# Keeping a Fourier layer's modes on the chip, on 128 partitions, between two passes of a two-layer kernel

**Profiler page.** How to read it: one execution, slowest core, us unless ns; L and a number is a source line. 1 busy time by engine, 2 the same in 40 slices (tenths; PEclk the granted TensorE clock), 3 DMA queues, 4 the chain that set the end, 5 groups by cost and what they waited for, 6 DMA issues and landing times.

```text
span 2082.7 us, 56521 instructions
## 1 busy us (share of the span) xinstructions
PE 1814.6 (87%) x23854; PEld 1395.4 (67%) x23854; DVE 1430.7 (69%) x2159; ACT 1147.3 (55%) x1877; POOL 282.2 (14%) x526
## 2 busy tenths in 40 slices
PE   5898998898199398788379999999999999999999
PEld 3555555555047376676367878878788787887887
DVE  5886887875346522232567888878788787887887
ACT  5765676664043211112356667766677666776665
POOL 0000000000001200000405014040130402304000
PEclk9999999999555599999689999999999999999999
DMA  8887887882975799995459888798887888878886
GB/s 307 310 297 260 284 292 263 288 293 91 195 92 87 199 246 261 271 242 160 152 161 329 309 285 295 306 329 315 289 294 295 319 315 296 296 291 319 307 320 242
DMA packets 210168, 546.79 MB, mean 263 GB/s; under 512 B 64323, under 2 KB 139587, under 8 KB 173635
## 3 DMA queue, kind: packets, MB, share of 16 engines
q1 hardware_dynamic: 150866, 458.18, 65.3%
q10 hardware_dynamic: 53680, 41.95, 7.8%
q0 software_dynamic: 5376, 43.07, 7.0%
HBM read 361.68 MB, written 148.96 MB: 245 GB/s over the span
## 4 chain that ended last, share of the span: by engine, by line
PE 43%; DMA 7%; DVE 1%; POOL 0%; issue 0%; ACT 0%; DVEq 0%; POOLq 0%
PE ps_y L1439 14%; PE ps_xt L1386 9%; PE ps_wave L1425 9%; DMA x_in<-in_x 7%; PE ps_col L1406 5%; PE ps_y L1429 5%; DVE by_channel L803 1%; DMA tile<-high_tile 0%; DVE low_tile L1329 0%; DMA planes_in<-planes 0%; POOL tile L1256 0%; PE ps_wave L1406 0%; POOL planes_in L1244 0%; DVE by_channel L804 0%; DVE y_out L1358 0%
## 5 line engine op out<-in xcount | busy, mean ns | idle before, releaser
L1288 ACT ACTIVATE x_turned<-ps_xt 128x512 f16<-128x512 f32 x512 | 305.6, 597 | 319.4 <-PE ps_xt L1386 319.4
L1439 PE MATMUL ps_y<-apply,x_turned 128*128 128x128 f16 x6144 | 427.2, 219 | 0.0
L1439 PEld LDWEIGHTS ps_y<-apply,x_turned 128*128 128x128 f16 x6144 | 376.6, 98 | 64.2
L1337 DVE TENSOR_TENSOR x_turned<-ps_xt,x_turned 128x512 f16<-128x512 f32 x512 | 351.6, 687 | 94.5 <-ACT x_turned L1288 94.5
L1358 DVE SCALAR_TENSOR_TENSOR y_out<-ps_y,relu 128x512 f32<-128x512 f32 x512 | 351.6, 687 | 19.9 <-PE ps_y L1439 1.1
L237 DVE TENSOR_TENSOR parts<-stage,parts 128x1024 f16<-128x1024 f32 x256 | 302.0, 1221 | 89.2 <-ACT parts L151 88.7
L1386 PE MATMUL ps_xt<-c_eye,x_in 128*128 128x128 f32 x2048 | 310.8, 274 | 11.1 <-DMA x_in<-in_x 11.1
L1298 ACT ACTIVATE relu<-ps_wave 128x512 f32<-128x512 f32 x512 | 303.4, 593 | 14.5 <-PE ps_wave L1425 14.5
L151 ACT ACTIVATE parts<-stage 128x1024 f16<-128x1024 f32 x256 | 254.4, 1049 | 45.5 <-issue 25.2
L314 PE MATMUL row_ps<-parts,c_rows_dft 128*64 128x512 f16 x1536 | 202.7, 390 | 71.4 <-DVE parts L237 62.0
L1329 DVE SCALAR_TENSOR_TENSOR low_tile<-ps_col,high_tile 128x512 f16<-128x512 f32 x248 | 171.1, 691 | 92.1 <-ACT high_tile L1281 92.1
(11 more groups left out here) (133 smaller groups left out, 1743.6 us busy)
## 6 DMA issues: line engine op xcount, KB each, us to landing
stage<-in_x SPq DMA_DIRECT2D x256, 512.0 KB, 5.0
x_in<-in_x SPq DMA_DIRECT2D x128, 1024.0 KB, 10.9
out_y<-y_out SPq DMA_DIRECT2D x128, 1024.0 KB, 6.9
fw_first<-in_fw SPq DMA_DIRECT2D x9, 2048.0 KB, 16.5
fw<-in_fw ACTq DMA_DIRECT2D x8, 2048.0 KB, 20.0
fw<-in_fw SPq DMA_DIRECT2D x8, 2048.0 KB, 18.0
fw_first<-in_fw ACTq DMA_DIRECT2D x7, 2048.0 KB, 20.6
tile<-high_tile POOLq DMA_DIRECT2D x48, 240.0 KB, 13.6
```

Source lines behind the costliest of these rows:

```text
L1288: nc.scalar.activation(turned[u % 2][:, 0, :, :], ps_turn[u % 2][:, :, :], ACT.Copy).then_inc(turn_high, 1)
L1337: nc.vector.tensor_tensor(v[:, 1, :, :], ps_turn[u % 2][:, :, :], v[:, 0, :, :], ALU.subtract).then_inc(turn_split, 1)
L1439: mm = nc.tensor.matmul(ps_y[u % 2][:, :, 2 * k:2 * k + 2], turned[u % 2][:, p, k, :], apply[:, bass.ds(b, 1), q, :, :].rearrange("p o c w ...
```

**Old kernel.**

| | before |
|---|---|
| time, median of 3 runs | 2086.52 us (2084.43 to 2096.21) |
| the profiled execution | 2084.49 us, span 2082.7 us |
| PE, DVE, ACT, POOL busy, share of the span | 87%, 69%, 55%, 14% |
| granted clock of PE | 0.93 mean; 0.50 from 560 to 697 us; 0.91 to 0.97 from 730 us to 930 us |
| 560 to 656 us (the products of layer 0) | PE busy 77.51 of 96.00 us, DVE 51.97, DMA 76 GB/s |
| 656 to 697 us (planes and second norm) | PE busy 22.23 of 41.00 us, DVE 35.44, DMA 150 GB/s |
| 730 to 930 us (layer 1's weights) | DMA share 0.91 to 1.06, 247 to 268 GB/s |
| pass 1, 100 to 480 us: ACT's split (L151) idle at the turn of an image | 25.2 us in 6 times |
| issues of layer 1's weights | 696.7, 712.7, 731.4, 747.9, ... 944.7 us: 14 intervals of 17.7 us in the mean |
| last store of modes in pass 1 | issued at 521.1 us; norm_0 begins at 526.25 us |
| GpSimd's subtraction in the second norm (L535, 6 times) | 1.14 to 4.35 us, DVE at work beside it |
| layer 0's planes: last store issued | 681.5 us; 2.0 to 11.4 us to landing, median 6.9 |

**Reference program.**

```python
def layer_0(v):                                    # v = group norm of x
    x_ft_trunc = rfftn(v, axes=(-3, -2))[..., :16, :16, :]
    out_ft[..., :16, :16, :] = einsum('bxyi,xyio->bxyo', x_ft_trunc, w)   # w differs from mode to mode
    return irfftn(out_ft) + v @ skip_kernel + skip_bias

def layer_1(v):                                    # v = group norm of layer 0's result
    a = rfft2(v)[:, :, :32, :32]
    out_ft[:, :, :32, :32] = complex_matmul(a, fw1)   # fw1, fw2: 64 x 64 x 32 x 32 x 2
    out_ft[:, :, N - 32:, :32] = complex_matmul(a, fw2)
    out = irfft2(out_ft)
    return relu(out @ W + b + out)

x = x + layer_0(_gn(x))
x = x + layer_1(_gn(x))
```

**Modification.** The eight images' modes are written by `pass_1` straight into `x1`, which has them in the layout of layer 1: the even rows of modes on partitions 0 to 63 and the odd rows on 64 to 127. The store to DRAM, the load back and the buffer `xm` are gone. `norm_0` works on `x1` in place: the pieces are half as many and have 128 partitions, with a block-diagonal weight `both` for the skip matrix; one bank of products is one pair of rows (an even and an odd one), taken with four copies where there were sixteen; sums, products and scalings of the second norm have 128 partitions and half the elements. The scaled input `mixed_in`, made before by 32 instructions of DVE of 256 elements, is made by 48 `tensor_tensor` of DVE and 16 of GpSimd, each of 128 elements on 64 partitions. GpSimd also copies `both` into `apply` for `pass_2`. Both slots of `fw1` and `fw2` are loaded within `norm_0`, where before it was the first alone. `pass_1` borrows `apply` for the two `columns_out`, for room.

```diff
-def pass_1(nc, B, x, modes_x, gram, rows_dft, cols_dft, eye):
+def pass_1(nc, B, x, modes, lent, gram, rows_dft, cols_dft, eye):
...
-        columns_out = [m.sb(f"columns_out{i}", [P, COLUMN_K, C]) for i in range(2)]
-        modes = m.sb("modes", [P, K1 // 2, 2 * K1])
+        columns_out = [lent[:, i * COLUMN_K * C:(i + 1) * COLUMN_K * C].rearrange("p (k c) -> p k c", c=C) for i in range(2)]
...
-        def modes_of(i):
-            return modes[:, :, :].rearrange("p (j i a) y -> p i a j y", i=2, a=COLUMN_K // 2)[:, i]
+        def modes_of(b, i, last):
+            image = modes[:, b:b + 1] if last else modes[:, bass.ds(b, 1), :, :, :]
+            return image.rearrange("p o (j i a) r y -> p i a (o j) (r y)", i=2, a=COLUMN_K // 2)[:, i]
...
-            def store_modes(b, last):
-                act.wait_ge(modes_taken, 2 * b + 4)
-                for q in range(2):
-                    dst = modes_x[b:b + 1] if last else modes_x[bass.ds(b, 1), :, :, :, :]
-                    act.dma_start(dst.rearrange("o c (k q) r y -> q c (o k) (r y)", q=2)[q],
-                                  modes[q * C:(q + 1) * C, :, :]).then_inc(modes_stored, 16)
...
-                        take_modes(b - 1)
-                if lag:
-                    store_modes(b - 1, False)
...
-            take_modes(B - 1)
-            store_modes(B - 1, True)
-            act.wait_ge(modes_stored, 32 * B + 1)
+            take_modes(B - 1, True)
...
+def norm_0(nc, B, gram, apply, planes_d, x1, fw, fw_first, fw_second, w):
...
-        xm = m.sb("x_modes", [P, B, K1, 2, K1])
...
         A = m.sb("A", [P, B, C])
+        both = m.sb("apply_both", [P, 2, B, 2, C], F16)
...
-        S = m.sb("S", [C, 2, K0, B, K0])
-        S_weighted, S_real = (x1[0:C, i * B // 2:(i + 1) * B // 2, :, :, :].rearrange("p b x r y -> p (b x r y)")
-                              .rearrange("p (r x b y) -> p r x b y", r=2, x=K0, b=B) for i in range(2))
-        cross_sum = m.sb("cross_sum", [C, B])
+        S = m.sb("S", [P, 2, KH, B, K0])
+        S_weighted = m.sb("S_weighted", [P, 2, KH, B, K0])
+        S_real = m.sb("S_real", [P, 2, KH, B, K0])
+        cross_sum = m.sb("cross_sum", [P, B])
...
-        xm_parts = [m.sb(f"xm_parts{i}", [C, 2, 512], F16) for i in range(2)]
+        xm_parts = [m.sb(f"xm_parts{i}", [P, 2, 512], F16) for i in range(2)]
...
-        PIECES = 4 * B
+        PIECES = 2 * B
 
         def piece(t):
-            b, q = divmod(t, 4)
-            return xm[0:C, b, :, :, :].rearrange("c x r y -> c (x r y)")[:, q * 512:(q + 1) * 512]
+            b, q = divmod(t, 2)
+            return x1[:, b, :, :, :].rearrange("p x r y -> p (x r y)")[:, q * 512:(q + 1) * 512]
...
+        def input_modes(d, r, q):
+            dst = mixed_in[d * C:(d + 1) * C, :, r, :].rearrange("p (k q y) b -> p q k y b", q=2, y=K0)[:, q]
+            src = x1[q * C:(q + 1) * C, :, 0:KH, r if d == 0 else 1 - r, 0:K0].rearrange("p b k y -> p k y b")
+            scale = (minus_rstd if (d, r) == (1, 0) else rstd)[q * C:(q + 1) * C, :]
+            return dst, src, scale
...
         def _(sp):
-            for b in range(B):
-                sp.dma_start(xm[0:C, b, :, :, :], modes_x[b]).then_inc(modes_landed, 16)
             for k in range(MODES // MC):
...
+            for f in range(2):
+                sp.dma_start(fw_slot(fw_second, f), fw_chunk(fw[f], f * (K1 - KC) * 2 * K1, 1)).then_inc(fw_landed, 16)
             sp.wait_ge(mix_ready, BANKS)
...
+            for d, other in ((0, 1), (1, 0)):
+                nc.gpsimd.memset(both[d * C:(d + 1) * C, :, :, other, :], 0.0).then_inc(both_zeroed, 1)
             for d, other in ((slice(0, C), 1), (slice(C, P), 0)):
                 nc.gpsimd.memset(apply[d, :, :, :, other], 0.0).then_inc(zeroed, 1)
+            pool.wait_ge(rstd_ready, 1)
+            for q in range(2):
+                dst, src, scale = input_modes(1, 1, q)
+                for k in range(KH):
+                    nc.gpsimd.tensor_tensor(dst[:, k], src[:, k], scale.unsqueeze(1).to_broadcast([C, K0, B]),
+                                            ALU.mult).then_inc(input_pool, 1)
             pool.wait_ge(zeroed, 2)
+            pool.wait_ge(both_ready, 4)
+            for d in range(2):
+                half = slice(d * C, (d + 1) * C)
+                for part in range(2):
+                    nc.gpsimd.tensor_copy(apply[half, :, part, :, d], both[half, part, :, d, :]).then_inc(apply_ready, 1)
+            pool.wait_ge(apply_ready, 4)
...
-            for b in range(B):
-                act.dma_start(xm[C:, b, 0:K0, :, :], modes_x[b, :, 0:K0]).then_inc(modes_landed, 16)
...
-                            nc.scalar.activation(x1[odd * C:(odd + 1) * C, b, :, :, :].rearrange("p x r y -> p x (r y)"),
-                                                 xm[0:C, b, odd::2, :, :].rearrange("p x r y -> p x (r y)"), ACT.Copy,
-                                                 scale=rstd[0:C, b:b + 1]).then_inc(x1_ready[1], 1)
+                        v = x1[:, b, :, :, :].rearrange("p x r y -> p (x r y)")
+                        nc.scalar.activation(v, v, ACT.Copy, scale=rstd[:, b:b + 1]).then_inc(x1_ready[1], 1)
                     break
...
             step(ins)
             step(nc.vector.tensor_reduce(sums[:, 1, :], scratch[:, :, :], AX.X, ALU.add))
             step(nc.vector.tensor_scalar(sums[:, 1, :], sums[:, 1, :], 1 / N / N, None, ALU.mult))
-            dve.wait_ge(modes_landed, 32 * B)
-            nc.vector.tensor_scalar(sums[:, 0, :], xm[:, :, 0, 0, 0], 1 / N, None, ALU.mult).then_inc(sums_ready, 1)
-            norm(0, P)
+            for d in range(2):
+                nc.vector.tensor_scalar(sums[d * C:(d + 1) * C, 0, :], x1[0:C, :, 0, 0, 0], 1 / N, None,
+                                        ALU.mult).then_inc(sums_ready, 1)
...
-            for b in range(B):
-                for d in range(2):
-                    rows = slice(d * C, (d + 1) * C)
-                    for r in range(2):
-                        src = xm[rows, b, 0:K0, r if d == 0 else 1 - r, 0:K0]
-                        dst = mixed_in[rows, :, r, b].rearrange("p (x y) -> p x y", x=K0)
-                        nc.vector.tensor_scalar(dst, src, rstd[rows, b:b + 1], -1.0 if (d, r) == (1, 0) else 1.0,
-                                                ALU.mult, ALU.mult)
+            dve.wait_ge(A_ready, 1)
...
+            dve.wait_ge(both_zeroed, 2)
+            halves = [slice(0, C), slice(C, P)]
+            for d, half in enumerate(halves):
+                ins = nc.vector.tensor_scalar(both[half, 0, :, d, :], A[half, :, :], 16.0, None, ALU.mult)
+                ins.then_inc(both_ready, 1)
+            dve.wait_ge(both_ready, 2)
+            for d, half in enumerate(halves):
+                nc.vector.scalar_tensor_tensor(out=both[half, 1, :, d, :], in0=A[half, :, :], scalar=16.0,
+                                               in1=both[half, 0, :, d, :], op0=ALU.mult,
+                                               op1=ALU.subtract).then_inc(both_ready, 1)
+            for d, r in ((0, 0), (0, 1), (1, 0)):
+                for q in range(2):
+                    dst, src, scale = input_modes(d, r, q)
+                    for k in range(KH):
+                        ins = nc.vector.tensor_tensor(dst[:, k], src[:, k], scale.unsqueeze(1).to_broadcast([C, K0, B]),
+                                                      ALU.mult)
+            step(ins)
+            dve.wait_ge(input_pool, K0)
             dve.wait_ge(const_ready, 1)
             step(nc.vector.tensor_scalar(const[:, :], ps_small[0:C, 64:64 + B], w["skip_bias"][:, 0:1], float(N),
                                          ALU.add, ALU.mult))
...
-                for odd in range(2):
-                    v = ps_mix[t % 2][odd * C:(odd + 1) * C, 0:MB * B].rearrange("p (k r b) -> p k r b", r=2, b=B)
-                    for r in range(2):
-                        for x0 in range(MB // K0):
-                            modes = v[:, x0 * K0 // 2:(x0 + 1) * K0 // 2, r, :].rearrange("p k b -> p b k")
-                            nc.vector.tensor_copy(S[:, r, t * MB // K0 + x0, :, odd::2], modes)
-                            ins = nc.vector.tensor_scalar(S_weighted[:, r, t * MB // K0 + x0, :, odd::2], modes, 2.0, None,
-                                                          ALU.mult)
+                for r in range(2):
+                    modes = ps_mix[t % 2][:, :, r, :].rearrange("p y b -> p b y")
+                    nc.vector.tensor_copy(S[:, r, t, :, :], modes)
+                    ins = nc.vector.tensor_scalar(S_weighted[:, r, t, :, :], modes, 2.0, None, ALU.mult)
                 ins.then_inc(mix_taken, 1)
...
             for b in range(B):
                 for r in range(2):
-                    ins = nc.vector.tensor_tensor(xm[0:C, b, 0:K0, r, 0:K0], xm[0:C, b, 0:K0, r, 0:K0],
+                    ins = nc.vector.tensor_tensor(x1[:, b, 0:KH, r, 0:K0], x1[:, b, 0:KH, r, 0:K0],
```

(130 more changed lines are left out.)

41 lines of the change are left out of this document (16 added, 25 removed).

**Predicted.** No engine is full around the change; waits between stages bound it. Gains of 22 (start of norm_0), 26 (products), 9 (second norm), 3 (layer 1's weights) and 7 us (pass 1) sum to 67 us: 2020 us, range 2002 to 2042.

**Effect.** Change in run time: -3.2%.

The changed kernel takes 2023.82 us (median of 4 runs, 2018.42 to 2027.07); the kernel before took 2091.36 us beside it (4 runs). The ratio is 0.9677, with a 95% interval of 0.9633 to 0.9721: faster by 3.2%. The profiled execution took 2027.07 us, with a span of 2025.2 us.

A forecast was written before the change was run, and what follows sets the result against it.

The forecast's parts named there:

- The round trip: Start of norm_0: without the modes' trip through DRAM, the 20.6 us wait and about 4.5 us of last store go.
- ACT's stops: Pass 1: the store stopped ACT for 4 us at each image's turn; 1 us counted seven times, 7 us gained.
- gain for the start of norm_0: Wait of 20.6 us and last store of about 4.5 us go, input costs about 2 us more: gain 22 us.
- Making the products' input: Start of norm_0: making mixed_in with 48 small DVE instructions and preparing `both` costs about 2 us more.
- worst case: GpSimd's 16 products contend with DVE's 48 at 4 us, mixed_in 50 us late, end near 2095 us; slower chance 0.02.
- The products: norm_0's products: with two sets of pieces a bank takes about 7.1 us, not 10.36; eight banks gain 26 us.
- its slot would land just in time: norm_0's products: conv keeps up with the shorter banks, its next slot landing just in time; the 26 us gain needs this.
- The second norm: End of norm_0: DVE and ACT chain some 16 us shorter, but planes' stores end the stage; gain 9 us.
- Layer 1's weights: mix_project: still bound by DMA at 17.7 us a load, one load fewer, first waits some 14 us; gain 3 us.

**Why the prediction was right in its sum, and where its steps were off.**

**The main cause.** The modes no longer go to DRAM and back, and the skip matrix is applied in half as many pieces, each on 128 partitions instead of 64. The first shows as 22.3 us less between the start of norm_0 and the zero mode (27.2 to 4.9 us) and part of the 11.7 us by which norm_0 starts earlier; the second as most of the 30.0 us by which the products are shorter. With the round trip alone put back, loading 4 MB where the kernel before loaded 6 MB, the kernel took 2047.66 us against 2025.96; with the pieces alone put back to 64 partitions it took 2039.50 us. These two account for 35.2 of the 63.1 us that separated the changed kernel (2025.96) from the one before (2089.06) on that chip. The rest was not isolated by runs of its own: by the traces it lies in the smaller load (10 us), in DVE's turn at each bank, and in the second norm.

**The round trip: right.** The prediction took the 20.6 us wait for the modes and 4.5 us for the last store as gained, and 7 us in pass 1 for ACT's stops: 32 us. The traces have 34.0 (11.7 + 22.3). With the round trip put back, norm_0 started 3.9 us later after the last copy of modes, and ACT's stops came back, 23.9 us in six times against 25.2 before. What these stops cost pass 1 is not shown to better than 2 to 7 us, as the start of norm_0 varies by 5.6 us among the executions without the store. The prediction's gain for the start of norm_0 was also added up short: 20.6 + 4.5 - 2 is 23.1, and it took 22.

**Making the products' input: the step that failed.** The prediction gave 2 us for 48 small instructions instead of 32 larger ones and for the new block-diagonal weight. It was 10.5: from the zero mode's sums to the first product 27.6 us instead of 17.1. The parts, after minus before: A's eight instructions 1.9 us (3.45 against 1.57 from the first one's start to the next step), the new weight 3.1 (before, the weight was made after the first product), the input itself 4.6 (16.2 against 11.6), and small instructions for the rest. The 4.6 us are of two kinds. Halving an instruction's elements from 256 to 128 brought its spacing only from 0.36 us to 0.29, or to 0.22 in the form with one factor, so 48 instructions at 0.29 us take 2.3 us more than 32 at 0.36. The other 2.3 us are the first eight of them, which took 0.58 us each as long as GpSimd worked. GpSimd's 16 products and four copies ran from 522.5 to 534.7 us, beside A, the new weight and these eight, and A took twice its time. No run took GpSimd's part away; that it is the cause rests on the same instructions in the same trace going from 0.58 to 0.29 us when it ended. The Trainium skill, page "SBUF — State Buffer", section "Who interferes with whom", says that a DVE instruction with two inputs in SBUF contends with a GpSimd instruction that reads SBUF; the trace agrees for A, which has two such inputs (3.42 us beside GpSimd, 1.66 us without). So the prediction's worst case named the right contention and put its price too high: it took 4 us for each of GpSimd's products, and they took 0.50 us each in the median.

**The products: right in mechanism, too small in size.** PE's order sets the bank, and with two pieces it is 6.44 us, not the 7.1 forecast. The 7.1 us are the durations added up (4 x 1.04 + 2 x 1.46), but the records of neighbours overlap: from start to start, eight modes take 0.97 us and a piece 1.39, which makes 6.66, and 16 modes in one go take 1.83 us instead of twice 0.97. In the kernel before, 0.8 us of each bank's 10.36 were PE's wait for DVE, which is gone. With four pieces put back, and DVE's four copies kept, the bank took 9.54 us, so of the 3.9 us that a bank became shorter, 3.1 us are the pieces and 0.8 us is what else changed in a bank, above all DVE's shorter turn. Against that stand two waits for conv, layer 0's weights, 1.84 and 1.28 us; the forecast that its slot would land just in time was a little too kind.

**The second norm: the direction right, the end of the stage partly for another reason.** The prediction had the chain of DVE and ACT shortened by 16 us, though half of the three times that it named (5.45, 9.16 and 9.35 us) is 12; ACT's scaling now ends 24.6 us behind the first plane, where it ended 39.0 behind, so 14.4 were gained. It had the planes' stores then end the stage about 30 us behind the products, a gain of 9 us. The stores do end it, but 34.0 us behind, a gain of 5.6, because layer 1's weights stand ahead of them. With 4 MB of these weights taken out of the stage, it ended 26.9 us behind the first plane. The Trainium skill, page "DMA: Bandwidth & Descriptors", section "Queues, rings and completion order", says that each DMA engine takes one queue's descriptors in ring order. The trace is in line with it: the planes, issued on SP's queue behind 8 MB of weights, landed after 10.5 us in the median, and after 9.2 with 4 MB ahead of them. Why they took only 6.9 before, with 4 MB ahead as well, is not shown.

**Layer 1's weights: the size right, what it meant wrong.** The prediction counted 3 us for the second slot of 4 MB, now loaded within norm_0, and nothing against it; mix_project did become 2.8 us shorter. Loading that slot late again made mix_project 8.0 us longer and the stretch from the first plane to the end of norm_0 7.0 us shorter, and the whole did not move (2025.26 against 2025.96 us). So this part of the change is neutral, and its cost was the missing term of the forecast for the second norm. After mix_project starts, DMA then rests for 12.5 us (2 GB/s) until a slot is free. As the slot is worth 8 us and the stage gained 2.8, something else made mix_project 4 to 5 us slower than before; no run shows what.

**What stays open.** The steps do not cancel. For the profiled pair the forecast's terms make 68.1 us and the trace 57.5: input -8.5, second norm -3.4, products +4.0, the zero mode +1.7, and pass_2 -4.4. The medians differ by 67.5 us beside each other, and by 63.1 in the second series. The prediction of 2020 us is 4 us from the median; that closeness is in part luck. Pass_2, whose code did not change, took 4.4 us longer in the profiled execution, and 1088 to 1096 us in the other executions of changed kernels against 1085.7 in the one of before; no run isolates this.

**What to carry to other kernels.**

Ask of each buffer that goes through DRAM whether its reader can take the layout that the writer has; here the wait at the stage's start was then gone, not hidden, and a second copy made for the layout went with it. Before moving a load ahead into an earlier stage, look whether DMA is idle there: here it was not, the load stood ahead of the stores that end the stage, and it gave 8 us in the next stage and took 7 in its own. Count small instructions by their number and not by their elements, and put nothing on GpSimd beside the DVE instructions that start the critical chain without a look at how long those take next to it.

**What the runs showed of the hardware that was not expected.**

- A float32 tensor_scalar of DVE on 64 partitions, with a strided output, follows its neighbour by 0.36 us at 256 elements and by 0.22 us at 128; a tensor_tensor with a broadcast factor by 0.29 us at 128. GpSimd was idle in all three.
- Eight scalar_tensor_tensor of 128x64 float32 took 1.66 us alone and 3.42 us with GpSimd's tensor_tensor beside them. Beside GpSimd, DVE's tensor_tensor of 128 elements came every 0.58 us and its tensor_scalar every 0.50 us, and both fell to the spacing above (0.29 and 0.22 us) as soon as GpSimd was done.
- PE's 96 matmul instructions for the planes (64*128, 64x64 f32, the same form and a granted clock of 0.50 in both) started every 0.22 us before and every 0.17 us after (20.7 us against 16.8 for all). Why is open.
